# Ten of sixteen sequences routed and sorted in the first feed-forward, in place of nine

**Profiler page.** How to read it: one execution, slowest core, us unless ns; L and a number is a source line. 1 busy time by engine, 2 the same in 40 slices (tenths; PEclk the granted TensorE clock), 3 DMA queues, 4 the chain that set the end, 5 groups by cost and what they waited for, 6 DMA issues and landing times.

```text
span 1042.3 us, 20328 instructions
## 1 busy us (share of the span) xinstructions
PE 976.7 (94%) x6512; PEld 546.3 (52%) x6512; DVE 787.7 (76%) x2255; ACT 834.1 (80%) x1194; POOL 528.4 (51%) x623
## 2 busy tenths in 40 slices
PE   7899999999999999999999999998999998888895
PEld 6687777533332488843333332232788852256573
DVE  6799999867667789857777777776777754458897
ACT  4655553599999988889999999997899987865553
POOL 5546777744345214354667776664100016546675
PEclk8999999999999999999999999998999998999998
DMA  6533233000051245420111111341444421133343
GB/s 186 168 144 132 103 100 102 16 18 20 19 167 40 75 140 165 145 81 25 37 37 37 37 35 36 105 128 31 132 132 153 142 77 43 46 124 111 126 155 121
DMA packets 59821, 96.15 MB, mean 92 GB/s; under 512 B 9179, under 2 KB 30403, under 8 KB 59715
## 3 DMA queue, kind: packets, MB, share of 16 engines
q1 hardware_dynamic: 47568, 71.50, 21.3%
q0 software_dynamic: 10752, 22.04, 7.0%
q10 hardware_dynamic: 1396, 1.31, 0.4%
HBM read 56.36 MB, written 38.45 MB: 91 GB/s over the span
## 4 chain that ended last, share of the span: by engine, by line
PE 51%; ACT 19%; issue 11%; DVE 8%; POOL 5%; DMA 4%; SPq 1%; ACTq 0%; another core or an unknown queue 0%; POOLq 0%; DVEq 0%
ACT probs L2006 12%; PE ps L1746 9%; PE ps L1731 6%; ACT sums L2006 5%; POOL found L1686 3%; PE ps L1363 3%; PE ps L1364 2%; PE ps L1365 2%; PE ps L1349 2%; PE ps L1374 2%; PE ps L1375 2%; PE ps L1379 2%; PE ps L1386 2%; PE ps L720 2%; DVE low L995 2%
## 5 line engine op out<-in xcount | busy, mean ns | idle before, releaser
L2006 ACT ACTIVATE probs<-ps 128x1024 f32<-128x1024 f32 x344 | 336.8, 1120 | 21.1 <-PE ps L1731 18.5
L1686 POOL DMA_INDIRECT found<-tiles,home x168 | 167.7, 998 | 196.4 <-ACT sums L2006 131.0
L1674 POOL DMA_INDIRECT sorted<-xn,slot x168 | 168.2, 1001 | 178.7 <-ACT probs L2006 62.9
L1746 PE MATMUL ps<-probs,value 128*32 128x512 f32 x1376 | 185.4, 611 | 3.0 <-ACT probs L2006 1.4
L2006 ACT ACTIVATE sums<-ps 128x1024 f32<-128x1024 f32 x168 | 173.5, 1122 | 6.0 <-PE ps L1731 5.7
L1731 PE MATMUL ps<-shared 32*128 32x512 f16 x1024 | 145.8, 388 | 19.9 <-ACT probs L2006 8.3
L1176 ACT ACTIVATE high<-ps 128x512 fp32r<-128x512 f32 x176 | 101.4, 594 | 72.0 <-PE ps L722 59.7
L995 DVE SCALAR_TENSOR_TENSOR low<-ps,high 128x512 fp32r<-128x512 f32 x176 | 112.8, 680 | 12.3 <-ACT high L1176 8.3
L1731 PEld LDWEIGHTS ps<-shared 32*128 32x128 f16 x1024 | 38.3, 91 | 158.0 <-ACT probs L2006 73.5
L1252 POOL TENSOR_TENSOR sums<-sums 128x512 f32<-128x512 f32 x59 | 76.5, 1297 | 69.7 <-DVE sums L1027 48.3
L1746 PE MATMUL ps<-sums,value 128*32 128x512 f32 x672 | 91.2, 615 | 0.0
(11 more groups left out here) (202 smaller groups left out, 1866.4 us busy)
## 6 DMA issues: line engine op xcount, KB each, us to landing
found<-sorted SPq DMA_DIRECT2D x56, 256.0 KB
tiles<-sums SPq DMA_DIRECT2D x56, 256.0 KB
probs<-gates SPq DMA_DIRECT2D x24, 512.0 KB
wide<-gates SPq DMA_DIRECT2D x20, 512.0 KB
sorted<-zeros SPq DMA_DIRECT2D x16, 512.0 KB
out<-X SPq DMA_DIRECT2D x15, 256.0 KB
sorted<-xn,slot POOLq DMA_INDIRECT x168
found<-tiles,home POOLq DMA_INDIRECT x168
```

The source lines that it names most:

```text
L1674: nc.gpsimd.indirect_dma_start(sorted_rows[group_of(q)], bass.IndirectOffsetOnAxis(ap=slot[:, q % XNS, k, j:j + 1], axis=0), xn[:, rows_sl ...
L1686: nc.gpsimd.indirect_dma_start(found[:, q % 2, k, j, :], None, tile_rows[group_of(q)], bass.IndirectOffsetOnAxis(ap=home[:, q, k, j:j + 1] ...
L1746: ins = nc.tensor.matmul(ps[q * W:(q + 1) * W, MIX, :], value[:, s % 2, sd, j, m, q, :], ring[ring_at(g * UNITS + 2 * j + q // 2)][:, q % ...
L2006: nc.scalar.activation(ring[ring_at(n)], ps[:, score_banks(n), :], ACT.Exp, scale=SCORE).then_inc(sm["a_probs"], 1)
```

**Old kernel.**

- time, median of 3 runs: 1042.99 us (1041.21 to 1044.26)
- profiled execution, its own time: 1044.09 us
- its span in the profile: 1042.3 us
- TensorE (PE) busy: 976.7 us, 94%
- ScalarE (ACT) busy: 834.1 us, 80%
- VectorE (DVE) busy: 787.7 us, 76%
- GpSimd (POOL) busy: 528.4 us, 51%
- chain that ended last: PE, ACT, issue, DVE: 51%, 19%, 11%, 8%

**Reference program.**

```python
x = L0_attn_x                                   # (16, 512, 128) float32
x = x + 0.5 * ffn(layernorm(x), ...)            # first feed-forward
x = x + attn(layernorm(x))                      # 16 heads of 8, per sequence
x = x + 0.5 * ffn(layernorm(x), ...)            # second feed-forward

def ffn(x, Wg, bg, W1, b1, W2, b2):             # 8 experts, the top 2 count
    xf = x.reshape(-1, D)
    probs = softmax(xf @ Wg + bg)
    w, idx = top_k(probs, 2)
    w = w / sum(w, axis=-1, keepdims=True)
    comb = sum(one_hot(idx, 8) * w[..., None], axis=1)
    h = relu(einsum('nd,edh->enh', xf, W1) + b1[:, None, :])
    y = einsum('enh,ehd->end', h, W2) + b2[:, None, :]
    return einsum('end,ne->nd', y, comb)
```

**Modification.** One sequence of the first feed-forward moves from the whole ones to the sorted ones: 6 whole, 10 sorted. Four routes run beside the whole sequences instead of five. The other six run two to a sequence beside the attention of sequences 0, 1 and 2. Sequence 3 then has none, and the first stream, now 2 * 10 + 7 = 27 tiles, starts after it in place of after sequence 4, with 3 routes of the second group beside it in place of 4. Within a sequence the two routes' steps are placed one after the other; the copy of the first route's logits out of PSUM comes after the next sequence's normalised rows. The base of the cleared rows is computed in sequence 2 (third head group) in place of sequence 3 (first head group). In sequence 3 GpSimd issues 16 sends. Some loads of the inputs and the gates' first spreads wait for other semaphores and come in other pieces.

```diff
-NJOBS = 9, 12
-EXTRA = 4
+NJOBS = 10, 12
+EXTRA = 3
...
-EARLY = 5
-LAST = NJOBS[0] - EARLY - 1, 12
-RUSH = LAST[0] + 1, LAST[1] + 1
+EARLY = WHOLE - 2
+RUSH = WHOLE - 3, 13
...
+def two_at(s):
+
+    return (EARLY + 2 * s, EARLY + 2 * s + 1) if 0 <= s < RUSH[0] else None
...
-                sp.wait_ge(sm["w1_shifted"], CHUNKS if e else CHUNKS // 2)
+                if e < E // 2:
+                    sp.wait_ge(sm["w1_low"], (e + AHEAD) * T // (PAIR * F))
+                else:
+                    sp.wait_ge(sm["w2_low"], (e + AHEAD - E // 2) * T // (PAIR * F))
                 spread_part(0, e)
             for n in range(1, WHOLE):
-                if n == 1:
-                    sp.wait_ge(sm["w1_low"], CHUNKS)
-                    sp.wait_ge(sm["w2_low"], CHUNKS)
...
# TensorE, beside the attention
+                    if k == 2 and hg == 1 and two is not None:
                         pe.wait_ge(sm["a_operands"], g + 2)
-                        route_logits(pe, job)
+                        route_logits(pe, two[0])
+                    if k == 2 and hg == 2 and (two is not None or job is not None):
+                        pe.wait_ge(sm["a_operands"], g + 2)
+                        if s == RUSH[0] - 1:
+                            group_base(pe, 0)
+                        route_logits(pe, job if two is None else two[1])
+                    if k == 2 and hg == 3 and two is not None:
+                        pe.wait_ge(sm["a_operands"], g + 2)
+                        route_counts(pe, two[0])
...
# VectorE, beside the attention
+                if hg == 1 and two is not None:
+                    route_copy_rows(dve, two[0])
...
+                if hg == 2 and two is not None:
+                    route_copy_logits(dve, two[1])
+                    if s == RUSH[0] - 1:
+                        group_tails(dve, 0)
...
+                if hg == 1 and two is not None:
+                    route_copy_logits(dve, two[0])
+                    route_rows(dve, two[1])
...
+                if hg == 1 and two is not None:
+                    route_rank(dve, two[0], (0, 1))
+                    route_copy_rows(dve, two[1])
+                    route_rank(dve, two[0], (2,))
...
+                if hg == 3 and two is not None:
+                    route_gates(dve, two[0])
+                    route_slots(dve, two[0])
+                    route_rank(dve, two[1])
...
# GpSimd, beside the attention
-                if s == RUSH[0]:
-                    if half == 0:
-                        pool.wait_ge(sm["a_probs"], first + LAST_SENDS[i])
-                        send(pool, earlier, i)
+                if two_earlier is not None:
+                    paced(i)
+                    send(pool, two_earlier[i // (TOPK * J)], i % (TOPK * J))
```

More of the change, by code:

```diff
@@ L62 @@
 LAST_PACE = 2, 3, 5, 6, 8, 9, 11, 12, 14, 15, 17, 18, 20, 21, 23, 24
-LAST_SENDS = 2, 4, 6, 8, 10, 12, 14, 16
 COLLECTED = {14: (1, 1, 1, 1, 1, 1, 1, 2) * 2, 15: (1, 1, 1, 1, 1, 1, 1, 2) * 2}
@@ L168, in job_at @@
 def job_at(s):
-    return s + EARLY if 0 <= s < RUSH[0] else s - TILED + GROUP[1] + EXTRA if TILED <= s < RUSH[1] else None
-def late(s):
-    return s >= TILED
+    return s - TILED + GROUP[1] + EXTRA if TILED <= s < RUSH[1] else None
+def two_at(s):
+    return (EARLY + 2 * s, EARLY + 2 * s + 1) if 0 <= s < RUSH[0] else None
 def extra_at(i, step):
@@ L307, in build @@
         found = sb("found", [P, 2, TOPK, J, D])
-        scratch = found[:, 1, :, :, :].rearrange("p k j d -> p (k j d)")
+        scratch = found[:, 0, :, :, :].rearrange("p k j d -> p (k j d)")
         past = scratch[:, 0:TILES * E].rearrange("p (t e) -> p t e", e=E)
@@ L431, in x_loaded @@
         def x_loaded(s):
-            return x_in_sems[{0: 0, 1: 1, 2: 2, 3: 2, 4: 3, 5: 3, 6: 3, 7: 4}.get(s, 3 + s // 4)]
+            return x_in_sems[{0: 0, 1: 1, 2: 2, 3: 2, 4: 3, 5: 3, 6: 4}.get(s, 5 + s // 11)]
         def stream(a, b):
@@ L556, in _ @@
                 if n < 4:
-                    load(*((8, 4), (4, 3), (12, 4))[n - 1])
+                    load(*((7, 4), (4, 2), (11, 5))[n - 1])
             sp.wait_ge(sm["set_up"], 3)
@@ L1530, in group_homes @@
             slots = slotf[:, 0:NJOBS[y], :, :].rearrange("p n k j -> p (n k j)")
-            room = probs[:, 0, :, :].rearrange("p o t -> p (o t)") if y else pairs[0]
+            room = probs[:, 0, :, :].rearrange("p o t -> p (o t)")
             beyond = room[:, 0:n * (E - 1)].rearrange("p (n e) -> p n e", e=E - 1)
@@ L1763, in attn_tensor @@
                 s, hg = g // G, g % G
-                job, earlier = job_at(s), job_at(s - 1)
+                job, earlier, two, two_earlier = job_at(s), job_at(s - 1), two_at(s), two_at(s - 1)
                 for k in range(UNITS):
@@ L1781, in attn_tensor @@
                             pe.wait_ge(sm["r_pos"], earlier + 1)
+                        if hg == 0 and two_earlier is not None:
+                            pe.wait_ge(sm["r_pos"], two_earlier[1] + 1)
                         if g == PAUSES[0]:
@@ L1785, in attn_tensor @@
                             pe.wait_ge(sm["f_xl"], WHOLE + 1)
-                        if hg == 1 + int(late(s)) and job is not None:
+                        if hg == 1 and two is not None:
+                            pe.wait_ge(sm["r_xnT"], two[0] + 1)
+                        if hg == 2 and two is not None:
+                            pe.wait_ge(sm["r_xnT"], two[1] + 1)
+                        elif hg == 2 and job is not None:
                             pe.wait_ge(sm["r_xnT"], job + 1)
-                        if hg == 2 and job is not None and not late(s):
-                            pe.wait_ge(sm["r_lg"], job + 1)
                         elif hg == 2 and s + 1 < S:
@@ L1792, in attn_tensor @@
                         attn_turn(pe, g + 1)
-                    if k == 2 and hg == 0 and s in LAST:
+                    if k == 2 and hg == 0 and s == RUSH[1] - 1:
                         pe.wait_ge(sm["a_operands"], g + 2)
-                        group_base(pe, LAST.index(s))
+                        group_base(pe, 1)
                     if k == 2 and hg == 0 and s in RUSH:
@@ L1798, in attn_tensor @@
                         group_total(pe, RUSH.index(s))
-                    if k == 2 and hg == 2 and job is not None and late(s):
+                    if k == 2 and hg == 1 and two is not None:
                         pe.wait_ge(sm["a_operands"], g + 2)
-                        route_logits(pe, job)
+                        route_logits(pe, two[0])
[7 more added lines that the diff above has]
+                        route_counts(pe, two[0])
                     if k == 4 and g % SIDES == 0 and g > a:
-                        if hg == 2 and job is not None and late(s):
-                            pe.wait_ge(sm["r_lg"], job + 1)
+                        if hg == 2 and (two is not None or job is not None):
+                            pe.wait_ge(sm["r_lg"], (job if two is None else two[1]) + 1)
+                        if hg == 2 and s == RUSH[0] - 1:
+                            pe.wait_ge(sm["g_zrowf"], 1)
                         if g + 1 < S * G:
                             pe.wait_ge(sm["a_operands"], g + 2)
-                        if hg == 0 and s in LAST:
-                            pe.wait_ge(sm["g_zrowf"], LAST.index(s) + 1)
+                        if hg == 0 and s == RUSH[1] - 1:
+                            pe.wait_ge(sm["g_zrowf"], 2)
                         if hg == 0 and s in RUSH:
@@ L1813, in attn_tensor @@
                         pe.wait_ge(sm["a_operands"], g + 2)
+                        if two is not None:
+                            pe.wait_ge(sm["r_lg"], two[0] + 1)
                         attn_means(pe, s + 1)
-                    if k == 6 and hg == 0 and job is not None and not late(s):
+                    if k == 6 and hg == 0 and two is not None:
                         pe.wait_ge(sm["a_operands"], g + 2)
                         reached(pe, sm["a_normed"], g // SIDES)
-                        route_turn(pe, job)
-                    if k == 6 and hg == 1 and job is not None:
+                        route_turn(pe, two[0])
+                    if k == 6 and hg == 1 and (two is not None or job is not None):
                         pe.wait_ge(sm["a_cent"], s + 2)
[L1821 to L1824, removed]
+                        route_turn(pe, job if two is None else two[1])
+                    if k == 6 and hg == 3 and two is not None:
+                        pe.wait_ge(sm["r_pos"], two[0] + 1)
+                        route_counts(pe, two[1])
                     if k == 6 and hg == 3 and job is not None:
@@ L1929, in attn_vector @@
                     route_slots(dve, earlier)
[L1930 to L1933, removed]
+                if hg == 0 and two_earlier is not None:
+                    route_slots(dve, two_earlier[1])
+                if hg == 1 and two is not None:
+                    route_copy_rows(dve, two[0])
```

(59 more changed lines are left out.)

**Predicted.** TensorE was taken to set the pace beside whole sequences, ScalarE in attention. From 1043 us, minus 26 for the sequence, plus 8 for tiles, 4.5 for routes and 0.5 for sends gave 1030 us, range 1023 to 1037.

**Outcome.** The kernel now needs 1.3% more time.

The changed kernel takes 1054.64 us (median of 10 runs, 1049.9 to 1060.06) where the kernel before took 1040.69 us (10 runs) beside it: ratio 1.013, 95% interval 1.0103 to 1.0157. It is slower by 14 us; 13 us less, 1030 us, was forecast. The profiled execution took 1052.45 us, its span is 1050.7 us; that of the kernel before is 1042.3 us, so the two profiles show 8.4 of the 14 us.

What follows compares the result with a forecast made beforehand.

Steps and rivals of the forecast that it cites:

- One whole sequence fewer: Whole-sequence stage, paced by TensorE: removing one whole sequence, which lies on the path, saves about 26 us.
- Two tiles more: First stream: two added tiles at 3.96 us each lie on the path and cost about 8 us.
- Two routes beside sequences 0 to 2: Attention sequences 0 to 2: VectorE and TensorE lose their slack, some operands and scores reach ScalarE late; 4.5 us in all.
- Sequence 3's sends: Attention sequence 3: 16 sends on GpSimd, the last landing near the first stream's start, were allowed 0.5 us.
- The other side: Attention sequences 0 to 2: two routes' in-order waits stretch each by over 7 us, ending about 1047 us; chance of slower 0.04.

**Why the prediction was wrong.**

The main cause of the slowdown is the order of work on two engines off the critical path. With two routes beside one attention sequence, VectorE's ranking of the first route stood ahead of copies that TensorE waits for, and TensorE's clock fell after such waits; and GpSimd issued the last rows for the first stream late. The kernel ran at 1.3% above the one before. With the ranking and the gates placed later on VectorE it ran at 0.5% above, with GpSimd's norms for the second group's first routes placed behind the sends at 0.4% above, and with both at 0.9994 of it (0.9972 to 1.0017). That accounts for the 14 us of slowdown. The forecast gain of 13 us did not come back with it, so about half of the miss of 27 us stays open.

Point by point:

- **One whole sequence fewer, 26 us.** 26.0 us in the profile (first exponential at 173.09 us for 199.10).
- **Two tiles more, 8 us.** The first stream took 6.6 us more, with one route fewer beside it.
- **Two routes beside sequences 0 to 2, 1.5 us each, 4.5 us in all.** This step failed. Four attention sequences took 144.6 us, 22.7 us more than before (152.31 less 30.4 for the fifth, 121.9). The two engines' added busy time was sized well (VectorE 20.8 to 27.6 us a sequence; TensorE 28.75 to 30.59 us where its clock stood at 1.00). But the forecast's own figures for TensorE, 28.75 plus 2, make 30.75 us, and not just "over 29", in 29.3 us: 1.45 of the 1.5 us were the amount of work, and next to nothing was left for the waits that it named. What was missing is where the work stands. VectorE takes its work in program order: a copy whose input was ready at 193.45 us began at 195.56, right behind the ranking. The Trainium skill, "PSUM — Partial Sum Buffer", section "Engine vs sequencer instructions", says that VectorE's queue is strictly first in, first out; the trace agrees. The same ranking moved behind that copy brought the stretch down to 135.2 us; left out, to 133.6 us. A sum of busy times in a window of 29 us could not show it; a deadline for each copy within its quarter of 7.3 us could have.
- **What multiplied it: the clock.** It was in no term. In the four attention sequences TensorE's clock stood at 1.00 before and at 0.93 in the mean after. In sequence 0, gaps of 1.21 and 0.69 us for VectorE's copies were followed by a granted clock of 0.56 and 0.59 in two windows of 4 us, and eight matmuls took 1.81 us in place of 1.06. In sequence 2 it fell after waits of 1.66 and 0.87 us for the same two copies, and once more in sequence 3. TensorE was busy 128.4 us in this stretch, and 120.2 us, at a clock of 0.99, when the ranking was moved: 8.1 of the 9.4 us that the move took out are matmuls that ran faster, and only 1.3 us are idle time. So late copies cost mostly through the clock (one profiled execution each). It is not the whole of the 22.7 us: TensorE's idle time rose from 4.6 to 16.3 us and stayed at 15.0 us with the ranking moved, and one sequence's length from 226.94 to 262.15 us stayed at 1.00 and still took 35.2 us.
- **Sequence 3's sends, 0.5 us.** This term was mis-sized: the wait for the first tile was 8.84 us. "Landing near the start" was named, but the chain behind the last send was not added up: 2.30 us to land, 0.81 us until the tile's load begins and 2.68 us of tile load, about 5.8 us from an issue that is itself late. Before the change the last send was issued 14.3 us ahead of the first tile, so this chain was hidden. GpSimd had 16 sends of about 1 us and three norms of 1.7 us among them, one straight ahead of the last send; another waited 2.87 us for VectorE's statistics, and the sends behind it waited too. With the norms behind the sends the last send left 6.6 us sooner and the wait was 1.89 us.
- **The other side.** A stretch of over 7 us a sequence, ending at 1047 us, was named as the strongest way to slower and given 4%. It is close to what happened (35.9, 35.2 and 37.4 us from sequence to sequence, where before it was 29.7, plus the late start). The mechanism was seen; its price and its chance were not.

The errors sum: 18.2 us on the routes and 8.3 us on the sends, less 1.4 us on the tiles and 3.8 us that came back after the first stream for a reason not looked into, make 21.3 us, which matches the 21.4 us from the forecast 13 us faster to the 8.4 us slower of the two profiles. The medians lie 5.6 us further apart than the profiles, and no profile splits that part.

Left open: with the ranking moved, a two-route sequence still takes 32.2 to 32.3 us (29.7 before), and the next one, which runs from the middle of sequence 2 to the middle of sequence 3, takes 36.5 us. TensorE still stands idle 15.0 us in the four sequences: 2.89 us for the moved ranking itself, 2.6 us in three waits at the matmuls that count the picks, 2.0 us in two for VectorE's norms, the rest in short ones. Twice the logits on TensorE (6 us more work) cost 3 us by time, within the intervals, and 6.1 us by one profile, so TensorE's own added 2 us a sequence is likely part of it. How the rest divides was not tried.

**What to carry to other kernels.**

When work is added to an engine that is off the critical path, do not ask whether it fits into the window, but which instruction of the critical engine waits for what stands behind it in the program, and move the work past that. Where a stage ends in a hand-over through DRAM, add up issue, landing and load from the last send, and keep other work behind that send: here the last send left 6.6 us later with three norms of 1.7 us, and one's wait of 2.87 us, among the sends than with the norms behind them. On TensorE, count a short wait more than once: here gaps of 1.9 us in all were followed by about 7 us at the lower clock.

**What was not expected of the hardware.**

- TensorE's clock fell after short gaps: 1.21 and 0.69 us idle within some 4 us in which it was busy 2.40 us, followed by about 7 us (196.3 to 203.4) at the lower level. Between 227 and 235 us gaps of 1.25 and 0.88 us left it at 1.00, though TensorE was busy only 2.25 us from 228 to 232 us; these rows do not tell the two cases apart.

```profile
228.00:232.00 4.00, 2.25 (x22) 0.74 (x22) 3.62 (x18) 3.09 (x4) 2.75 (x4) 1.00 0.10 34
```

- The clock differs between executions of one kernel: of the changed kernel's, the one of 1060.06 us had a mean granted clock of 0.964, the one of 1050.11 us 0.980.
- An operation of 128x32 elements on VectorE, 0.19 us as a rule, took 1.04 us once, in the ranking of sequence 0 (191.13 to 192.17 us), and the one that writes the gates took 0.82 us in place of 0.17 at 227.18 and 262.39 us. Each time GpSimd ran its square at the same moment, and the two ended within 0.05 us of each other; the gates' operation shows the same before the change (246.41 to 247.23 us, square to 247.20 us). So 0.85 us of the ranking's length coincides with GpSimd's square; no run took the square away.

```profile
191.13 1.04 DVE L1420 TENSOR_TENSOR alike<-rlg,rtop 128x32 f32<-128x32 f32 x1
191.09 1.04 POOL L2057 TENSOR_TENSOR square<-cent 128x512 f32<-128x512 f32 x1 [1.39 <-DVE cent L1858]
```
